# Latent attention: value sums of two steps issued together at every second step

**Profile.** How to read it: one execution, slowest core, us unless ns; L and a number is a source line. 1 busy time by engine, 2 the same in 40 slices (tenths; PEclk the granted TensorE clock), 3 DMA queues, 4 the chain that set the end, 5 groups by cost and what they waited for, 6 DMA issues and landing times. The chain is left out here.

```text
span 1498.3 us, 26083 instructions
## 1 busy us (share of the span) xinstructions
PE 1249.5 (83%) x8848; PEld 750.2 (50%) x8851; DVE 806.8 (54%) x1809; ACT 763.5 (51%) x1457; POOL 318.3 (21%) x554
## 2 busy tenths in 40 slices
PE   4869999999999878985666998898854499999991
PEld 2313444444444364443254634644552499999991
DVE  5877777777777154327876445733444123332233
ACT  3827777777777723653874675246310133333330
POOL 2822222222222201136400000211205211111110
PEclk8959999999999999997688999999965699999996
DMA  6670443321320011000001000420063111111115
GB/s 206 223 230 24 112 106 94 87 65 34 76 66 23 2 38 57 2 4 18 1 1 34 1 1 4 150 114 2 4 193 109 55 39 35 39 35 35 37 34 175
DMA packets 66880, 96.09 MB, mean 64 GB/s; under 512 B 11089, under 2 KB 56947, under 8 KB 65235
## 3 DMA queue, kind: packets, MB, share of 16 engines
q1 hardware_dynamic: 61254, 83.29, 19.3%
q0 software_dynamic: 3408, 9.34, 1.7%
q10 hardware_dynamic: 2112, 2.10, 0.4%
HBM read 65.15 MB, written 29.17 MB: 63 GB/s over the span
## 5 line engine op out<-in xcount | busy, mean ns | idle before, releaser
L824 DVE CUSTOM_DVE_ANT_0 faded_scores_sb<-banks,inner_sb 128x1024 f32<-128x1024 f32 x256 | 303.3, 1222 | 92.2 <-PE banks L663 90.9
L923 ACT ACTIVATE xt_sb<-banks 128x512 f32<-128x512 f32 x344 | 178.9, 604 | 71.8 <-PE banks L670 71.8
L670 PE MATMUL banks<-q_stack_sb,k_stack_sb 99*128 99x128 bf16 (+3 forms) x960 | 180.4, 296 | 5.9 <-ACT xt_sb L923 2.6
L663 PE MATMUL banks<-k_stack_sb,q_stack_sb 96*128 96x512 bf16 (+3 forms) x704 | 163.1, 337 | 7.2 <-DVE peak_sb L824 4.1
L670 PEld LDWEIGHTS banks<-q_stack_sb,k_stack_sb 99*128 99x128 bf16 x960 | 70.4, 97 | 159.5 <-ACT xt_sb L923 66.6
L2105 PEld LDWEIGHTS banks<-slots_xt_sb,tile_w_sb 128*128 128x128 f32 x1248 | 147.0, 194 | 1.9
L2105 PE MATMUL banks<-slots_xt_sb,tile_w_sb 128*128 128x128 f32 x1248 | 147.1, 277 | 0.0
L2117 PE MATMUL banks<-experts_w_sb,xt_sb 128*128 x624 | 141.2, 379 | 1.3 <-issue 1.3
L2151 ACT ACTIVATE slots_xt_sb<-banks 128x256 f32<-128x256 f32 x39 | 14.9, 383 | 214.5 <-PE banks L2091 214.5
L2117 PEld LDWEIGHTS banks<-experts_w_sb,xt_sb 128*128 128x128 f32 x624 | 115.5, 190 | 15.8 <-issue 1.7
L923 ACT ACTIVATE probs_sb<-banks 128x512 f32<-128x512 f32 x168 | 87.4, 605 | 34.0 <-PE banks L670 34.0
(11 more groups left out here) (308 smaller groups left out, 2086.6 us busy)
## 6 DMA issues: line engine op xcount, KB each, us to landing
experts_w_sb<-in_L_ffn_W SPq DMA_DIRECT2D x16, 1024.0 KB, 12.0
k_stack_sb<-k_parts SPq DMA_DIRECT2D x48, 256.0 KB, 4.8
q_stack_sb<-q_parts SPq DMA_DIRECT2D x96, 128.0 KB, 3.5
q_parts<-parts_sb SPq DMA_DIRECT2D x16, 384.0 KB, 2.6
k_parts<-parts_sb SPq DMA_DIRECT2D x16, 384.0 KB, 3.5
slots_x<-zeros_sb SPq DMA_DIRECT2D x3, 1677.0 KB, 10.9
slots_x_sb<-slots_x SPq DMA_DIRECT2D x39, 129.0 KB, 2.1
xt_sb<-outputs_y SPq DMA_DIRECT2D x8, 512.0 KB, 6.3
```

Of the source, the lines that this page charges most:

```text
L663: last = pe.matmul(k.ps[:, 2 * (tile % 2) + half, lo - half * G:hi - half * G], stacks.q[0:ROWS, g % 3, version, h, j * P:(j + 1) * P], st ...
L670: return pe.matmul(k.ps[:, bank, at:at + hi - lo], stacks.k[0:ROWS + PARTS, g // 2 % 2, version, h, kt * P:(kt + 1) * P], stacks.q[0:ROWS ...
L824: dve.tensor_tensor_reduce(out=junk[:, tile % 2, :], in0=tile_scores(tile), in1=inner[:, window(tile)], scale=1.0, scalar=-3.0e38, op0=ALU ...
L923: act.activation(out, k.ps[:, bank_of((exp_done, u + 1)), :], ACT.Exp).then_inc(exp_done, 1)
```

**Timings so far.**

| what | value |
|---|---|
| time, median of 3 | 1498.95 us (1497.92 to 1499.29) |
| the profiled execution, own time | 1500.03 us |
| its span | 1498.3 us |
| TensorE matmuls (PE) busy | 1249.5 us, 83% of the span |
| VectorE (DVE) busy | 806.8 us, 54% |
| ScalarE (ACT) busy | 763.5 us, 51% |
| GpSimd (POOL) busy | 318.3 us, 21% |
| value sums, line 711 | 121 to 526 us from the span's start |

**Computes.**

```python
q = x @ Wq; k = x @ Wk; v = x @ Wv
latent_kv = (k + v) @ W_down_kv
k_rec = latent_kv @ W_up_k
v_rec = latent_kv @ W_up_v
# 16 heads of 16 channels
scores = einsum('bhqd,bhkd->bhqk', qh, kh) * scale
decay = exp(-0.01 * 0.01 * abs(idx[:, None] - idx[None, :]))
attn = softmax(clip(clip(scores) * decay), axis=-1)
out = einsum('bhqk,bhkd->bhqd', attn, vh)
```

**Patch.** The loop over steps no longer issues one step's value sums at each step. At odd steps it issues those of steps s - 3 and s - 2, one behind the other; at even steps none. The loop behind it, which sums the last two steps, stays as it is.

```diff
             for g in range(GROUPS):
                 for i in range(QT):
-                    if g * QT + i >= 2:
-                        sum_values(g * QT + i - 2)
+                    if i % 2 == 1 and g * QT + i >= 3:
+                        for s in range(g * QT + i - 3, g * QT + i - 1):
+                            sum_values(s)
                     for x in range(2):
                         for h in range(2 * x, 2 * x + 2):
                             key_scores(g, i, h)
```

**Forecast.** The prediction took TensorE to bound the stage. Ring cost +0.4 to 0.45 less 0.1 to 0.2 saved gave near +0.3 us a pair, +19 us over 64 pairs, plus 6 us for extra work: 1524 us, between 1508 and 1538.

**Effect.** The kernel now needs 1.4% more time.

The changed kernel took 1519.35 us (median of 4, 1519.13 to 1523.6), the kernel before 1498.64 us in the same comparison. The ratio is 1.0145, 95% interval 1.0127 to 1.0163: 20.7 us slower. The profiled execution took 1519.41 us, with a span of 1517.7 us.

The account below looks back on a forecast made before the run.

Parts of the forecast that it names:

- TensorE bounds the stage: Attention stage: TensorE is the bounding engine, busy 49.70 of 50 us at full clock, ScalarE 37.08 and VectorE 38.37.
- The saved entry into the sums and exit from them: Value sums of a pair of steps: one entry and one exit less, saving 0.1 to 0.2 us a pair.
- The ring's cost: Joined key phase: ninth bank waits for the sixth exponential through three banks, adding 0.4 to 0.45 us a pair.
- VectorE "hardly adds": Joined key phase: VectorE, some 1.2 us a tile, allows the fourth score tile at about 3.6 us, hardly adding.
- The extra work in three pairs of four: Three pairs of a group's four: copy of the mix, its turning or peaks' copy add 0.4 us a group, +6 us.
- The other side, 1489 us, with the waits hidden: Joined phase: waits hidden, only saved switches count, 64 x 0.15 = 10 us, giving 1489 us; faster given 8%.

**Why the prediction was right in its mechanism, and what was mis-sized.**

**The main cause.** The kernel became 20.7 us slower because TensorE, the engine that bounds the stage, now waits in every pair of steps. The joined order lets it make nine banks of key scores without sums among them. It has three banks of lead over ScalarE, whose exponentials come every 0.52 us, and from the sixth bank on it waits for them. In a pair of steps with no other work, the joined stretch of key scores takes 4.28 us where the two separate ones took 3.91; while the long sums run, ScalarE stands idle for 1.85 us. With the columns of the exponentials and of VectorE's row peaks both halved, the same stretch took 3.86 us, and a group 24.44 us against 25.01 for the separate order with the same halvings. With the sums delayed by a step but not joined (and ScalarE's copy of the finished sums a step later) the kernel took 1493.5 us, no slower than before. A second wait in the same ring of banks adds to it: once in a group VectorE frees a bank late. That pair lost 0.57 us and the plain one 0.23, of 1.27 us a group.

**TensorE bounds the stage.** This held: it was busy 49.70 of 50 us before, at a granted clock of 1.00. It is no contradiction that this fell to 47.98 afterwards; a bound engine can be made to wait by the order of its own work.

**The saved entry into the sums and exit from them, put at 0.1 to 0.2 us a pair.** Measured: the sums of a pair went from 2.215 to 2.075 us in the mean, 0.14. With exponentials and peaks halved, the whole pair gained 6.13 - 5.94 = 0.19 us. The Trainium skill, page "TensorEngine Tiling (Array Packing)", section "Key Properties", says that a change of tiling mode drains TensorE. The trace agrees so far as one entry into the 128x32 sums and one exit less are worth 0.14 us here; how much of that is the drain no run separates.

**The ring's cost, put at 0.4 to 0.45 us.** This is the term that was mis-sized, by a little. It measured 4.28 - 3.91 = 0.37 us, so that a plain pair lost 0.37 - 0.14 = 0.23 us and not near 0.3. The forecast's own terms, 3.65 us to the ninth bank and 0.2 and 0.43 behind it, add up to 4.28 us, which it rounded up to 4.3 to 4.35. That they meet the measured length so closely is in part luck: the ninth bank began 3.53 us into the phase, 0.12 earlier than forecast, and 0.75 us lay behind it, 0.12 more. The mechanism, that the ninth bank waits for the sixth exponential, was right to the bank: with ScalarE's copy of the finished sums moved from behind the first to behind the sixth exponential, the phase that holds it fell from 4.77 to 4.28 us. Over 64 pairs 0.07 us is 4.5 us, about what the forecast of 1524 us lies above the measured 1519.35. This closeness is in part luck too, since the last two groups, without score tiles, and the clock there (below) were not in the sum.

**VectorE "hardly adds".** The forecast had VectorE free the fourth score tile's banks at about 3.6 us, before TensorE comes to that tile. They came free at 3.60 (328.59 - 324.99), and the term held in the kernel as changed, where halving VectorE's peaks left the plain phase at 4.28 us. But the margin was 0.08 us: with only the exponentials halved the phase stopped at 4.20, on VectorE's release of the score tiles. A sum that named only ScalarE would have promised too much of a faster ScalarE: the plain phase is 3.86 us only when both are faster. The Trainium skill, page "Perfetto Trace Analysis", section "Optimization Strategy", says that the same gap repeating on the engine that should be saturated can mean too little PSUM for the next tile. The waits agree, with two rings running short within 0.1 us of each other.

**The extra work in three pairs of four, put at 0.4 us a group.** Measured: 1.27 us a group less 4 x 0.23, so 0.35. Its parts don't all have the same sign: +0.18 for ScalarE's copy of the finished sums (the mix), +0.34 for its transposing (turning) by TensorE, and -0.17 for the turned peaks. Perhaps the peaks' matmul and wait fill time that TensorE would have waited anyway; that wasn't tried. The turning was the largest because VectorE takes the peaks of two tiles before the weighting that frees the ring's bank; with peaks over half the columns that phase fell from 5.26 to 4.67 us.

**The other side, 1489 us, with the waits hidden.** That would have needed both leads, over ScalarE and over VectorE, to last through the phase. Only with exponentials and peaks both halved did TensorE run at its own pace, 3.86 us; with whole ones the leads were the limit.

**What to carry to other kernels.**

Work of a second kind between matmuls that feed a slower engine is not only overhead: it is where that engine catches up. Before joining two such stretches, count the buffers of lead, lay the consumer's pace against the number of items in the joined stretch, and do so for every ring (here ScalarE's banks and VectorE's tiles ended within 0.1 us of each other). Then look at what else the consumers do in that stretch: an extra operation ahead of the release that the last item waits for costs its length (0.49 us here), and one behind it nothing.

**What the runs showed that was not expected.**

- With the sums separate but one step later, and the copy of the mix moved with them out of the phase of step 1, the kernel was faster than before: 1493.5 us against 1499.11. The kernel before spends 0.31 us a group more in that phase than in a plain one, which this work had not priced. The two edits were not run apart.
- Single traces differ ahead of the stage. Its first score tile started between 84.1 and 88.9 us in the eight traces, and no edit lies ahead of it in TensorE's program; in the changed kernel it came 3.4 us earlier than in the kernel before. So a few us between two single runs need not come from the stage.
- In the last groups there are no score tiles left, and TensorE has gaps between its phases. In three of the joined kernels (as changed, with the copy later, and with the peaks halved) its granted clock fell there from 2.4 to 1.2 GHz, for some 3 us at a time. In the changed kernel a pair's sums that met it took 3.48 us for 2.07. The columns are the stretch, its length, the busy time of PE, PEld, DVE, ACT and POOL, the granted clock (1.00 is 2.4 GHz), the DMA share and GB/s:

```profile
520.00:523.70 3.70, 2.52 (x11) 0.68 (x9) 0.00 (x0) 3.53 (x8) 0.91 (x2) 1.00 0.00 0
524.00:527.00 3.00, 3.00 (x21) 0.99 (x24) 0.00 (x0) 1.18 (x3) 0.01 (x1) 0.50 0.00 0
```

  TensorE had been busy 2.52 of 3.70 us before the fall. In the kernel with the copy moved and the sums joined it fell three times in the last two groups of the profiled execution (sums of 3.77, 3.77 and 3.69 us); that execution took 1519.26 us, the longest of the five, and the others 1511.3 to 1513.23. Whether these falls make up its extra time wasn't tried. Neither the kernel before nor the separate order with later sums shows one there. It is 1.4 us of the 20.7 in the changed kernel's trace.
- Of the 19.4 us between the two spans, the stage makes 22, less the 3.4 us by which the changed kernel's trace was early at its start. The last 0.8 us lies behind the stage and was not followed up.
